# A six-stage decoder kernel: the first attention's batches staggered, expert chunks in pairs, and side jobs moved

## The edit

Stage A runs batch 0 through to its residual, with batch 1's products behind it; batch 1 ends between the first scores of X. The identity is loaded ahead of the other constants. The value fold (`X_values`), the bias of X (`X_bias`) and the context's keys and values for E (`E_kv`) move from the start into the loop of X, and the items of X_LATE change places. ScalarE takes over the copies of X_A and X_V, half of the key copies and the high half of the keys of X. The query of head 1 gets a bank that no score uses. In D the low half of the queries moves from GpSimd to VectorE. In M two chunks are done together, and one side job follows each pair. The diff, cut to its core:

```diff
 X_LATE = {
-    1: [("turnx", "X", 1)], 2: [("split", "X", 1), ("tokens", 1)], 3: [("keys", "X", 1)], 4: [("F_main",)],
-    5: [("limits",)],
+    0: [("X_values", 1), ("stats", "X", 1)], 1: [("hat", "X", 1)], 2: [("turnx", "X", 1)], 3: [("split", "X", 1), ("tokens", 1)],
+    4: [("keys", "X", 1)], 5: [("limits",)], 6: [("E_kv",)], 7: [("X_bias",)], 13: [("F_main",)],
     8: [("x_add", "X", 0)], 9: [("stats", "F", 0)], 10: [("hat", "F", 0)], 11: [("turnx", "F", 0)],
     12: [("split", "F", 0), ("F_gate", 0)], 14: [("F_split", 0, 0)], 15: [("F_split", 0, 1)]}
+U_READERS = {"tokens", "E_kv", "X_bias", "F_gate"}
...
-late_m, M_ITEMS = [[("x_add", "D", 1)], *late_chain(1)], [*late_d[15], ("chunk", 2), *late_d[16]]
-for n in range(3, 30):
-    if n % 3 != 2 and late_m:
-        M_ITEMS += late_m.pop(0)
-    M_ITEMS.append(("chunk", n))
+M_PAIRS = range(2, B * NE * NM, 2)
+M_LATE = {2 * i: items for i, items in enumerate(late_chain(1), 1)}
+M_ITEMS = [("x_add", "D", 1), *late_d[15]]
+for n in M_PAIRS:
+    M_ITEMS += [("pair", n), *(late_d[16] if n == 2 else []), *M_LATE.get(n, [])]
...
-        X_S, X_T, X_U, X_W, X_Q = ((0, 1), (2, 3)), (4, 5), 6, 7, (4, 0)
+        X_S, X_T, X_U, X_W, X_Q = ((0, 1), (2, 3)), (4, 5), 6, 7, (2, 7, 0)
...
-            load(consts[:], t["consts"], ld["consts"])
+            load(consts[:, 0:P], t["consts"][:, 0:P], ld["ident"])
             load(A_wqkvT[:], t["A_wqkvT"], ld["A_wqkvT"])
+            load(rows[:, 0:FIRST_ROWS], t["rows"][:, 0:FIRST_ROWS].to_broadcast((P, FIRST_ROWS)), ld["rows"])
+            load(consts[:, P:N_CONSTS], t["consts"][:, P:N_CONSTS], ld["consts"])
...
-            def split_q(gh):
-
-                p = gh % 2
-                pool.wait_ge(q_hi_s, gh + 1)
-                g.tensor_tensor(q_lo[p][:], q_full[p][:], q_hi[p][:], ALU.subtract).then_inc(q_ready, 1)
...
-                if gh + 2 < 2 * HEADS:
-                    split_q(gh + 2)
...
+            def d_query_lo(gh):
+
+                p = gh % 2
+                dve.wait_ge(q_hi_s, gh + 1)
+                v.tensor_tensor(q_lo[p][:], q_full[p][:], q_hi[p][:], ALU.subtract).then_inc(q_ready, 1)
...
-            ln_stats_of("A", 0)
-            ln_stats_of("A", 1)
-            ln_hat_of("A", 0)
-            ln_hat_of("A", 1)
...
+            a_kv_copy(0)
+            dve.wait_ge(ld["cols"], 16)
+            a_gram(0)
+            a_products(0)
...
+            a_norms(0)
+            a_divide(0)
...
+            a_add(0)
+            ln_stats_of("X", 0)
+            a_kv_copy(1)
             ln_hat_of("X", 0)
-            dve.wait_ge(w_b_mm, 1)
-            v.tensor_copy(X_r0[:], bank[3][:, 0:H]).then_inc(w_bias, 1)
-            v.tensor_tensor(X_bias[:], bank[7][:, 0:P], row("X_bo"), ALU.add).then_inc(w_bias, 1)
-            ln_hat_of("X", 1)
-
+            dve.wait_ge(fills, 2)
+            a_gram(1)
             split_z("X", 0)
             keys("X", 0)
-            dve.wait_ge(e_kv_mm, 1)
-            v.tensor_scalar(flat(e_kT[:]), bank[7][:, 0:B * C], col("E_bk"), SCALE, ALU.add, ALU.mult).then_inc(e_k_s, 1)
-            v.tensor_tensor(e_v[:], bank[7][0:C, 2 * P:4 * P].rearrange("c (b d) -> c b d", b=B),
-                            rows[0:C, ROWS["E_bv"]:ROWS["E_bv"] + P].unsqueeze(1).to_broadcast((C, B, P)),
-                            ALU.add).then_inc(e_v_s, 1)
+            a_products(1)
             x_query_lo(0)
...
+            a_norms(1)
...
             max_scores(0, 0)
             max_scores(0, 1)
+            a_divide(1)
             reciprocals(0, 0)
-            tokens(0)
             max_scores(0, 2)
             reciprocals(0, 1)
             max_scores(0, 3)
+            x_query_lo(1)
             reciprocals(0, 2)
+            a_add(1)
             reciprocals(0, 3)
-            x_query_lo(1)
+            tokens(0)
...
                     max_scores(gh + 1, 3)
+                if gh + 2 < 2 * HEADS:
+                    d_query_lo(gh + 2)
+                if more:
                     reciprocals(gh + 1, 2)
...
+            def x_values(i):
+
+                if i:
+                    pe.wait_ge(w_v, 1)
+                for h in range(4 * i, 4 * i + 4):
+                    last = mm(tile_of(X_W, h % 4), X_WvT[:, h, :], X_Wo[:, h, :])
+                last.then_inc(w_v_mm, 1)
+
+            def x_bias():
+                for h in range(H):
+                    last = mm(bank[X_U][:, 0:P], col("X_bv", 1, h).to_broadcast((P, P)), X_Wo[:, h, :], h == 0, h == H - 1)
+                last.then_inc(w_b_mm, 1)
...
+            pe.wait_ge(ld["ident"], 16)
+            turnx("A", 0)
+            pe.wait_ge(ld["A_wqkvT"], 16)
+            pe.wait_ge(ln_xT, 1)
+            a_keys(0, 0)
+            a_keys(0, 1)
+            a_queries(0)
+            turnx("A", 1)
+            pe.wait_ge(ld["consts"], 16)
+            a_gram(0)
+            a_vsums(0)
+            a_squares(0)
+            a_outputs(0)
+            a_norms(0)
...
+            a_turn(0)
+            pe.wait_ge(ln_xT, 2)
+            a_keys(1, 0)
+            pe.wait_ge(ld["A_woutT"], 16)
+            a_project(0)
...
+            a_keys(1, 1)
+            a_queries(1)
...
+            a_gram(1)
             turnx("X", 0)
-
-            pe.wait_ge(ld["ctxT"], 16)
-            pe.wait_ge(ld["E_W"], 3 * 16)
-            pe.wait_ge(w_bias, 2)
-            mm(bank[7][:, 0:B * C], E_Wk[:], flat(ctxT[:]))
-            for b in range(B):
-                last = mm(bank[7][0:C, (2 + b) * P:(3 + b) * P], ctxT[:, b, :], E_Wv[:])
-            last.then_inc(e_kv_mm, 1)
-
-            pe.wait_ge(x_written[1], W_A)
+            a_vsums(1)
+            a_squares(1)
+            pe.wait_ge(a_n2, 1)
             x_queries(0)
+            a_outputs(1)
+            a_norms(1)
             scores(0, 0)
             scores(0, 1)
-            pe.wait_ge(e_v_s, 1)
+            pe.wait_ge(a_n2, 2)
             tokens(0)
             scores(0, 2)
+            a_turn(1)
+            x_queries(1)
             scores(0, 3)
-            x_queries(1)
+            a_project(1)
+            pe.wait_ge(ld["X_Wvo"], 2 * 16)
+            pe.wait_ge(q_ready, 2)
+            x_values(0)
...
+            def m_pair(n):
+
+                for m in range(n + 2, min(n + 4, M_CHUNKS)):
+                    m_hidden(m)
+                m_output(n)
+                m_output(n + 1)
+
+            do["pair"] = m_pair
```

More of the change, by code:

```diff
@@ L542, in e_beta @@
                 add_row(b, row("ln_beta"), "E")
-            do = {"stats": norm, "F_main": f_main, "F_gate": f_gate, "F_split": f_split,
+            def x_bias():
+                pool.wait_ge(w_bias, 1)
+                for b in range(B):
+                    add_row(b, X_bias[:], "X")
+                g.tensor_copy(ident_bf[:], ident).then_inc(bf_ready, 1)
+                g.tensor_copy(causal_bf[:], const("causal", P)).then_inc(bf_ready, 1)
+            do = {"stats": norm, "F_main": f_main, "F_gate": f_gate, "F_split": f_split, "X_bias": x_bias,
                   "E_o": e_o_piece, "E_s": e_beta}
@@ L549, in _ @@
             norm("A", 1)
+            pool.wait_ge(ld["rows"], 16)
+            for b in range(B):
+                add_row(b, row("A_b_out"), "A")
+            pool.wait_ge(ld["ident"], 16)
+            pool.wait_ge(ld["consts"], 16)
             pool.wait_ge(c_stats, 1)
@@ L554, in _ @@
             g.tensor_tensor(c_rstd[:], c_var[:], minus_half[0:C, 0:B], ALU.pow).then_inc(c_rstd_s, 1)
-            pool.wait_ge(ld["rows"], 16)
-            for b in range(B):
[L557 to L564, removed]
+            pool.wait_ge(w_a, 1)
             split_w(0)
@@ L567, in _ @@
             norm("X", 0)
[L568 to L571, removed]
+            pool.wait_ge(q_ready, 1)
+            context_tokens()
             split_w(2)
@@ L691, in m_gates_piece, with x_keys, a_keys, a_root @@
                 a.copy(gT[b][:], bank[LATE_BANK[b]][0:NE, :]).then_inc(m_gT, 1)
-            do = {"turnx": turnx, "tokens": tokens, "F_gate": f_gate, "hidden": f_gelu, "chunk": lambda n: f_gelu(n + 2),
+            def x_keys(kind, b):
+                if kind == "X":
+                    act.wait_ge(ln_xT, ln_index("X", b) + 1)
+                    act.wait_ge(pad_ready, b + 1)
+                    act.wait_ge(c_zT, 1)
+                    a.mul(k_hi[b][:], xT[b][:], SCALE).then_inc(k_hi_s, 1)
+            def x_values(i):
+                act.wait_ge(w_v_mm, i + 1)
+                a.copy(flat(X_V[:, 4 * i:4 * i + 4, :]), bank[X_W]).then_inc(w_v, 1)
+            do = {"turnx": turnx, "tokens": tokens, "keys": x_keys, "X_values": x_values, "F_gate": f_gate, "hidden": f_gelu, "chunk": lambda n: f_gelu(n + 2),
                   "E_q": e_q_piece, "E_exp": e_exp_piece, "E_t": e_t_piece,
                   "M_lang": m_lang, "M_best": m_best, "M_gates": m_gates_piece}
-            for b in range(B):
-                turnx("A", b)
+            def a_keys(b):
+                act.wait_ge(a_kv_mm, 2 * b + 1)
```

(183 more changed lines are left out.)

119 lines of the change are left out of this document (72 added, 47 removed).

## The program it belongs to

```python
x = x + _L0_attn_ref(_layernorm(x), ...)      # "A": 16 heads, dots / norm(dots) instead of softmax
x = x + _L0_xattn_ref(ctx, _layernorm(x), ...)  # "X": 8 heads; keys = 512 tokens and 77 of the context
x = x + _L0_ffn_ref(_layernorm(x), ...)       # "F": a main expert and the best 2 of 8, gated by batch
x = x + _L1_attn_ref(_layernorm(x), ...)      # "D": 8 causal heads, one key and value head
x = x + _L1_xattn_ref(_layernorm(x), ctx, ...)  # "E": one masked head over the context
x = x + _L1_ffn_ref(_layernorm(x), ...)       # "M": best 2 of 8 experts by token; all 8 are computed
```

## Baseline

| | |
|---|---|
| time of the profiled execution | 538.13 us |
| span of the profile | 536.1 us |
| TensorE products (PE) busy | 491.8 us (92%) |
| TensorE weight loads (PEld) busy | 417.7 us (78%) |
| VectorE (DVE) busy | 305.1 us (57%) |
| ScalarE (ACT) busy | 278.6 us (52%) |
| GpSimd (POOL) busy | 192.4 us (36%) |
| chain that ended last: PE / DVE / POOL / ACT | 66% / 14% / 7% / 6% |
| in it, POOL q_lo L480 (low half of the causal queries) | 3% |

### Profiler output for the unedited kernel

One profiled execution on the slowest core, in us unless ns is written; L12 is line 12 of the kernel. 1 busy time (PEld: TensorE's weight loads), 2 busy tenths in 40 slices (PEclk: granted clock), 3 DMA queues, 4 the chain that ended last, 5 costly groups with the idle time before them and its releaser, 6 DMA issues.

```text
span 536.1 us, 8979 instructions
## 1 busy us (share of the span) xinstructions
PE 491.8 (92%) x3156; PEld 417.7 (78%) x3156; DVE 305.1 (57%) x852; ACT 278.6 (52%) x592; POOL 192.4 (36%) x290
## 2 busy tenths in 40 slices
PE   4986898999999999998899999999998999889997
PEld 2875677888888888787787676777767788879996
DVE  5457767777778677823636655575677223431211
ACT  2123665657665656565445554546555355564442
POOL 3224333433343234531526766576674001000000
PEclk9988999999999999999999999999999999999999
DMA  8900000000000002001700000000000000000000
GB/s 240 285 2 0 1 2 0 2 1 1 1 1 2 1 17 73 0 1 49 199 1 2 20 21 1 21 21 21 0 21 1 1 1 2 0 1 21 0 2 21
DMA packets 17441, 14.17 MB, mean 26 GB/s; under 512 B 2899, under 2 KB 14325, under 8 KB 17397
## 3 DMA queue, kind: packets, MB, share of 16 engines
q1 hardware_dynamic: 17397, 13.60, 9.1%
HBM read 13.07 MB, written 0.52 MB: 25 GB/s over the span
## 4 chain that ended last, share of the span: by engine, by line
PE 66%; DVE 14%; POOL 7%; ACT 6%; issue 4%; DMA 1%; SPq 0%; POOLq 0%; DVEq 0%; ACTq 0%
PE psum L1277 57%; PE psum L1442 6%; POOL q_lo L480 3%; DVE neg_max L1053 3%; PE psum L1488 2%; DVE pT_lo L1074 2%; POOL probs L487 2%; DVE xhat L853 2%; ACT q_hi L759 1%; PE psum L1291 1%; ACT pT_hi L753 1%; DMA A_wqkvT<-A_wqkvT_dram 1%; ACT probs L744 1%; DVE bn L842 1%; POOL rstd L441 1%
## 5 line engine op out<-in xcount | busy, mean ns | idle before, releaser
L744 ACT ACTIVATE probs<-psum,neg_max 128x592 f32<-128x592 f32 (+4 forms) x128 | 82.2, 642 | 94.5 <-DVE neg_max L1053 94.3
L487 POOL TENSOR_SCALAR probs<-probs,rdenom 128x589 f32<-128x589 f32 (+4 forms) x128 | 82.2, 647 | 129.7 <-DVE rdenom L1068 129.2
L1053 DVE TENSOR_REDUCE neg_max<-psum 128x1 f32<-128x592 f32 (+4 forms) x128 | 79.9, 626 | 39.4 <-PE psum L1277 39.2
L1277 PE MATMUL psum<-k_hi,q_hi 128*128 128x296 f32 (+1 forms) x192 | 71.2, 371 | 3.6 <-DVE q_lo L1036 2.1
L1277 PEld LDWEIGHTS psum<-M_w,h_full 128*128 128x128 f32 x512 | 66.7, 191 | 5.7
L648 ACT ACTIVATE h_full<-psum,M_b 128x512 f32<-128x512 f32 x64 | 43.9, 687 | 52.0 <-PE psum L1277 51.3
L1277 PE MATMUL psum<-M_w,h_full 128*128 128x128 f32 x512 | 67.1, 274 | 0.0
L1074 DVE TENSOR_TENSOR pT_lo<-psum,pT_hi 128x512 fp32r<-128x512 f32 (+1 forms) x80 | 53.1, 680 | 24.0 <-ACT pT_hi L753 23.9
L1277 PE MATMUL psum<-z_hi,w_hi 128*128 128x512 f32 x120 | 58.5, 487 | 4.3 <-ACT probs L744 1.7
L1277 PE MATMUL psum<-k_hi,q_lo 128*128 128x296 f32 (+1 forms) x192 | 59.3, 309 | 0.0
L1277 PE MATMUL psum<-k_lo,q_hi 128*128 128x296 f32 (+1 forms) x192 | 59.3, 309 | 0.0
(11 more groups left out here) (240 smaller groups left out, 926.4 us busy)
## 6 DMA issues: line engine op xcount, KB each, us to landing
M_w<-M_w_dram SPq DMA_DIRECT2D x8, 256.0 KB, 2.7
F_W1e<-F_W1e_dram SPq DMA_DIRECT2D x4, 256.0 KB, 2.9
F_W2e<-F_W2e_dram SPq DMA_DIRECT2D x4, 256.0 KB, 3.0
consts<-consts_dram SPq DMA_DIRECT2D x1, 524.5 KB, 5.6
x<-x_dram SPq DMA_DIRECT2D x2, 256.0 KB, 3.1
X_WqT<-X_WqT_dram SPq DMA_DIRECT2D x1, 512.0 KB, 6.7
X_WkT<-X_WkvT_dram SPq DMA_DIRECT2D x1, 512.0 KB, 7.9
X_WvT<-X_WkvT_dram SPq DMA_DIRECT2D x1, 512.0 KB, 6.7
```

Of the source, the lines that this page charges most:

```text
L487: g.tensor_scalar(probs[hd.p][:, i, 0:n], probs[hd.p][:, i, 0:n], rdenom[:, hd.p, i:i + 1], 1.0, ALU.mult, ALU.mult).then_inc(probs_ready, 1)
L744: a.activation(dst, src, ACT.Exp, bias=neg_max[:, hd.p, i:i + 1], accum_out=sums[:, hd.p, i:i + 1]).then_inc(exp_done, 1)
L1053: v.tensor_reduce(neg_max[:, hd.p, i:i + 1], scores, axes, ALU.max, negate=True).then_inc(max_ready, 1)
L1277: return nc.tensor.matmul(out, lhsT, rhs, start=start, stop=stop, skip_group_check=True)
```

## Timing with the edit

Faster: a run takes 2.8% less time than it did.

The changed kernel takes 523.71 us (median, 523.12 to 524.01) against 539.2 us of the kernel before in the same comparison: a ratio of 0.9721, 95% interval 0.97 to 0.9741, or 15.5 us.

A forecast was written before the change was run, and what follows sets the result against it. The prediction took TensorE to bound the kernel, busy 492 of 536 us; 7 - 1 (start) + 3.5 (causal stage) + 2.5 + 2.5 (experts) = 14.5 us off 539.7 gave 525 us, range 517 to 532.

The forecast's parts named there:

- Start: 7 us won, 1 us lost again: Start: batch 0 ahead, other batch's products cover serial work; 7 of 13 us won, 1 us lost in the fuller loop.
- the slow way that the prediction named: Start, causal stage and cross-attention loop: crowded VectorE order and moved jobs eat the gain, about 543 us; slower given 0.04.
- moved jobs that stall the cross-attention loop: Cross-attention loop: jobs moved there from the start stall it for the rest of the gain; slower given 0.04.
- late maxima in the causal stage: Start and causal stage: crowded VectorE order delays maxima and reciprocals, about 0.7 us per head over 16 heads.
- The 543 us: Whole kernel: time forecast if VectorE's crowded order and the moved jobs undo the gain; slower given 0.04.
- Causal stage: 3.5 us: Causal stage: low half on VectorE no longer delays GpSimd's probabilities, awaited ten times, 4.8 us; 3.5 us won.
- fewer changes of kind: Experts: pairs halve changes between kinds of product, some 31 times about 0.08 us; 2.5 us won.
- 2.5 us from waits: Experts: batch 1's side jobs, one per pair with more cover, shrink waits such as 1.42 and 1.57 us; 2.5 us.

## Looking back

### Why the prediction was right, and where its terms were wrong

The main cause: the change takes away waits of TensorE, the engine that bounds the kernel, in three stages that add up. By the two profiles these are 4.1 us from the staggered start together with the loop behind it, 4.9 us from the low half of the causal queries on VectorE, and 4.9 us from expert pairs with sparser side jobs, of 13.9 us of span; the time fell from 539.2 to 523.71 us. Of the 13.9 us, 44.3 - 33.3 = 11.0 are idle time of TensorE and 2.9 its busy time. Each part was separated on the chip. With the low half alone back on GpSimd the kernel took 527.92 us and the causal stage its old 136.5 us, and TensorE's wait for GpSimd's probabilities was back, ten times, 4.8 us. With the old start but the two other parts it took 529.03 us. With single chunks but sparse side jobs it took 525.72 us, and the experts 112.3 us instead of 110.2 us with pairs and 115.1 us before.

The sum, 14.5 us off to 525 us, came out right; its terms erred both ways.

- **Start: 7 us won, 1 us lost again.** The prediction counted 9.5 us of idle time and 3.5 us of a lower granted clock at the start, and took it that products of one batch would cover 7 of these 13 us while the other batch is normed and projected. In the changed kernel TensorE idled 1.9 us from 26 to 60 us, at a granted clock of 1.00 where it had been 0.82 and 0.83 in two stretches. The net of 6 us was somewhat too large: it measured 4.1 us by the profiles and 5.3 us by the time of the run with the old start. Both of its steps were too mild. The first turned (transposed) probabilities of the cross-attention came 12.9 us earlier, and the loop behind them gave 8.8 us back. About 4 us of both are products that were only moved into the loop, where TensorE was busy 221.2 us instead of 217.1 (1.05 us for the second half of the value fold, about 2.0 for the bias and 0.9 for the context's keys and values); these the prediction rightly left out of its sum. Without them about 8.9 us were won, not 7, and 4.8 lost, not 1. Of the loss, 1.2 us are TensorE's new waits for what VectorE makes of the moved products. Most of it, 3.9 us, is one detail that the prediction passed over: VectorE's side jobs were also moved behind the maxima of the next head. There they stood before the low half of the turned probabilities, for which TensorE waited nine times, 5.9 us in all. With the jobs put back ahead of the maxima these waits were gone, 1.8 us of others came, and the kernel took 519.78 us. So a part of the slow way that the prediction named, moved jobs that stall the cross-attention loop, did come true inside a faster kernel. Its other part, late maxima in the causal stage, did not: TensorE's wait for the exponentials there was 0.3 us before and after. The 543 us that it gave for this way are not worked out: 16 times 0.7 us on top of 525 us make 536.
- **Causal stage: 3.5 us.** The prediction had GpSimd's low half of the queries hold up the probabilities behind it, for which TensorE waited 4.8 us. Right in its mechanism, short in size: the stage measured 4.9 us less by the profiles, and by the times it is 527.92 - 523.71 = 4.2 us. TensorE's idle time in the stage fell by 3.4 us, as counted; the other 1.5 us left the busy time of its products, which the prediction put at nothing, and why is not shown. GpSimd's list is done in order. In the kernel before it stood idle for ScalarE's high half 33.8 us over the 16 heads (10.6 of it at once), and took 1.27 us for the low half of each, with three normalisations behind it. On VectorE the low half takes 0.68 us, and TensorE waited for it three times, 1.9 us in all. The page GPSIMD Engine Reference of the Trainium skill, section 4.1 Engine selection, puts elementwise operations of two inputs on GpSimd at about twice VectorE's time; the trace agrees with 1.27 to 0.68, a factor of 1.9. The place in the list counts besides the engine's speed: with the low half on GpSimd behind the normalisations the kernel took 564.23 us, and the scores of the next heads waited 33.2 us for it.
- **Experts: 2.5 us from fewer changes of kind and 2.5 us from waits.** The sum of 5.0 met the measured 4.9; the split was wrong. The prediction read 0.08 us at each change between split and plain products and took 31 of them as saved. A group of split products that follows another does save 0.08 us, as read, but the longer run of plain products takes it back: sixteen take 1.70 us where two runs of eight took 0.81 us each. A pair takes 3.175 us against 3.190 for two single chunks, about 0.5 us over 31 pairs. The waits gave the rest: 4.4 us before (the gates 1.6, the normalised tokens 1.4, the exponentials 1.1, a GELU 0.3), 1.7 with sparse jobs and single chunks, 0.2 with pairs. The prediction had counted about half of them.

So terms that were too small (the causal stage, the experts' waits) made up for terms that were too large (the net of the start, the changes of kind). That they cancelled to within a microsecond was luck: the total is better evidence for the stages than for the reasons given inside them.

What stays open: how the 12.9 us of the lead at the start divide between the stagger, the query bank, the earlier identity and the copies given to ScalarE was not tried. Nor was it told apart how much of the causal stage's gain is the faster engine and how much the place in the list.

### What to carry to other kernels

Side jobs in a loop belong where their engine would wait anyway, ahead of the wait and not behind it: 1.9 us of the same work, in the same head, cost TensorE a wait of 1.39 us behind it and one of 0.54 us ahead of it. An instruction that waits for another engine holds up everything behind it in its engine's list, so look at what stands behind it before you ask how long it takes. A gap seen at one kind of boundary (0.08 us at a first product) is saved only if the pace of the whole cycle shows it; measure the cycle.

### What was not expected of the hardware

The first products of the changed start ran at half their later pace, though the granted clock of that window (7.70 to 15.00 us) is shown as 1.00, the 2.4 GHz level. TensorE's timeline of the changed kernel:

```profile
7.78 1.09 PE L1339 MATMUL psum<-consts,xhat 128*128 128x128 f32 x4 [7.78 <-DVE xhat L878]
9.64 3.75 PE L1325 MATMUL psum<-A_wqkvT,xT 128*128 128x256 f32 x8 [0.77 <-ACT xT L628]
13.18 1.91 PE L1325 MATMUL psum<-xT,A_wqkvT 128*128 128x512 f32 x2
14.89 1.06 PE L1339 MATMUL psum<-consts,xhat 128*128 128x128 f32 x4
```

The first products of the kernel before, with the same groups:

```profile
7.99 2.19 PE L1291 MATMUL psum<-consts,xhat 128*128 128x128 f32 x8 [7.99 <-DMA A_wqkvT<-A_wqkvT_dram]
9.97 1.62 PE L1277 MATMUL psum<-xT,A_wqkvT 128*128 128x512 f32 x2
11.43 1.89 PE L1277 MATMUL psum<-A_wqkvT,xT 128*128 128x256 f32 x8
13.15 1.02 PE L1277 MATMUL psum<-xT,A_wqkvT 128*128 128x512 f32 x2
```

Eight records of key products start in 13.18 - 9.64 = 3.54 us, against 13.15 - 11.43 = 1.72 us in the kernel before, where TensorE had worked since 7.99 us without a gap; in the changed kernel it idled 0.77 us before them. Transposes and queries show the same: four transposes took 1.09 us, and 0.60 at 31.12 us; the two queries 14.89 - 13.18 = 1.71 us, and 14.01 - 13.15 = 0.86 for the second two of the kernel before. The page TensorE: Matmul & The Clock Gate of the Trainium skill, section What's actually happening, says that the throttled state is the default and activity releases it; the doubled times agree with that, the recorded 1.00 does not.

The kernel before pays for its first products too, only that these are others: its eight transposes start in 9.97 - 7.99 = 1.98 us, and its first two queries in 11.43 - 9.97 = 1.46 us against 0.86 for the second two. So the 3.54 - 1.72 = 1.8 us more on the key products are not a pure loss against it.

Where the full pace sets in differs between executions, and that is the scatter of the changed start. With the low half of the causal queries alone back on GpSimd, and the start as in the change, the queries behind the keys already took 0.86 us and the Gram products began at 14.41 us; in the changed kernel's profile they began at 15.74. In all five profiles with this start, the first turned probabilities of the cross-attention come 29.1 to 29.2 us after these, at 43.5 to 44.9 us.

The old start, run again with the later stages changed, had a granted clock of 0.66 from 46 to 60 us where the profile of the kernel before had 0.88. The kernel before varies likewise: of seven executions on the chip of that run the fastest took 537.6 us at a mean granted clock of 0.997, the slowest 541.11 us at 0.986. The four executions of the changed kernel lie within 0.9 us, at 0.998 to 1.000.
